# Spreading bq's sum over the partitions by a matmul, with small loads moved among the first units

**Profiler page.** One profiled execution on the slowest core, in us unless ns is written; L12 is line 12 of the kernel. 1 busy time (PEld: TensorE's weight loads), 2 busy tenths in 40 slices (PEclk: granted clock), 3 DMA queues, 4 the chain that ended last, 5 costly groups with the idle time before them and its releaser, 6 DMA issues.

```text
span 1301.1 us, 27282 instructions; the slowest of 8 cores (1275.8 to 1301.1 us)
## 1 busy us (share of the span) xinstructions
PE 1190.8 (92%) x10234; PEld 899.8 (69%) x10234; DVE 809.0 (62%) x1237; ACT 445.7 (34%) x721; POOL 218.4 (17%) x326
## 2 busy tenths in 40 slices
PE   1389989999999994999999999999999999998896
PEld 0268868888888883876666666666689985554553
DVE  0170005875767574567777888888665544897895
ACT  0001011111111110047776776677731100555456
POOL 4000011020202011000010010100000012564662
PEclk9989999999999997999999999999999999999998
DMA  9999999989899999100030030300363035667767
GB/s 81 108 163 167 169 133 168 170 142 174 137 171 142 185 143 178 29 23 14 15 79 13 14 80 12 77 15 15 64 132 76 14 64 134 205 232 217 244 228 280
DMA packets 81153, 153.19 MB, mean 118 GB/s; under 512 B 13696, under 2 KB 40704, under 8 KB 78848
## 3 DMA queue, kind: packets, MB, share of 16 engines
q0 software_dynamic: 26160, 89.26, 43.5%
q1 hardware_dynamic: 54864, 62.19, 15.9%
HBM read 193.48 MB, written 47.19 MB: 185 GB/s over the span
## 4 chain that ended last, share of the span: by engine, by line
PE 51%; DMA 26%; DVE 12%; issue 7%; ACT 1%; POOL 1%; another core or an unknown queue 0%; DVEq 0%; ACTq 0%; SPq 0%; POOLq 0%
PE pF L585 26%; DMA wqs<-wq 15%; PE pF L750 5%; PE pS L622 5%; DVE wqk L966 4%; DMA xT<-xt 4%; DMA z<-za 3%; DMA y<-yo 3%; PE pN L653 3%; DVE wr L948 3%; PE pS L637 2%; PE pF L580 2%; PE pM L771 2%; PE pN L771 2%; DVE sq L1079 1%
## 5 line engine op out<-in xcount | busy, mean ns | idle before, releaser
L585 PE MATMUL pF<-w,xT 128*128 128x256 bf16 x6656 | 778.4, 274 | 59.5 <-DMA w<-wt 33.6
L585 PEld LDWEIGHTS pF<-w,xT 128*128 128x128 bf16 x6656 | 639.6, 98 | 178.6 <-issue 100.1
L845 ACT ACTIVATE p<-pS 128x1024 bf16<-128x1024 f32 x256 | 248.1, 1021 | 172.9 <-PE pS L637 172.5
L966 DVE TENSOR_REDUCE wqk<-wqs 128x64 bf16<-128x2048 bf16 x64 | 145.0, 2282 | 184.1 <-DMA wqs<-wq 184.1
L825 ACT ACTIVATE za<-pF 128x256 bf16<-128x256 f32 x112 | 43.0, 384 | 368.2 <-PE pF L585 347.9
L948 DVE TENSOR_REDUCE wr<-w 128x64 bf16<-128x2048 bf16 x44 | 160.3, 3657 | 1.5 <-DVE w L939 0.8
L750 PE MATMUL pF<-w,xT 128*128 128x512 bf16 x512 | 125.8, 379 | 2.2 <-DMA w<-wt 2.2
L475 POOL TENSOR_TENSOR row<-tm,row 128x512 bf16<-128x512 f32 x96 | 110.7, 1155 | 97.2 <-DVE tm L1241 71.2
L917 ACT ACTIVATE yo<-row,nm,rs 128x512 f32<-128x512 bf16 x96 | 75.1, 809 | 72.3 <-DMA y<-yo 70.0
L750 PEld LDWEIGHTS pF<-w,xT 128*128 128x128 bf16 x512 | 49.8, 98 | 58.1 <-issue 3.6
L55 POOL DMA_DIRECT2D wqs<-wq x64 | 33.9, 531 | 268.5 <-DVE wqk L966 268.5
(11 more groups left out here) (120 smaller groups left out, 855.8 us busy)
## 6 DMA issues: line engine op xcount, KB each, us to landing
w<-wt POOLq DMA_DIRECT2D x64, 512.0 KB, 14.6
wqs<-wq POOLq DMA_DIRECT2D x64, 512.0 KB, 11.1
y<-yo SPq DMA_DIRECT2D x96, 256.0 KB, 3.2
xT<-xt POOLq DMA_DIRECT2D x15, 1024.0 KB, 113.6
y<-y SPq DMA_DIRECT2D x32, 256.0 KB, 3.0
z<-za SPq DMA_DIRECT2D x112, 64.0 KB, 9.5
row<-z SPq DMA_DIRECT2D x16, 448.0 KB, 5.5
z<-zo SPq DMA_DIRECT2D x96, 64.0 KB, 1.5
```

The source lines that it names most:

```text
L585: ins = te.matmul(out[:, 0:HW], xT[:, t, c, :], W[SLOT[h]][:, c, :], start=(c == 0), stop=(kind == "z" and c == NCH - 1))
L845: s_ex.inc(sc.activation(PB[n % 2][:, x * 1024:x * 1024 + 1024], pS[x], AF.Exp, scale=SCALE_Q))
L966: s_wqr.inc(v.reduce_sum(wqk[:, c, 64 * half:64 * half + 64], src, axis=AX.X))
```

**Old kernel.**

| what | us |
|---|---|
| time, median of 3 (range) | 1302.79 (1301.85 to 1305.32) |
| profiled execution: its time | 1302.67 |
| its span (slowest core, core 5) | 1301.1 |
| spans of the eight cores | 1275.8 to 1301.1 |
| TensorE matmul busy, slowest core | 1190.8 |
| VectorE busy | 809.0 |
| query units (line 622), start | 506.46 |

**Task.**

```python
q = jnp.einsum('bsD,Ddh->bsdh', x, Wq) + bq          # h: 32 heads
k = (jnp.einsum('bsD,Ddh->bsdh', x, Wk) + bk)[..., 0]
v = (jnp.einsum('bsD,Ddh->bsdh', x, Wv) + bv)[..., 0]
scores = jnp.einsum('bsdh,bse->bsde', q, k) * scale
p = jax.nn.softmax(scores, axis=-1)
...
out = jnp.broadcast_to(o[..., None], o.shape + (n_heads,))
x = layernorm(x + out)
...
y = layernorm(x + base_out + lora)
```

**Change tried.** bq's sum is no longer written to DRAM and read back to all partitions. VectorE copies it along a row of `biasqk`, a float32 matmul against the identity (128x128) puts its transpose into PSUM after unit 100, and VectorE copies that back ahead of the first q. The float32 identity, `sel`, bq and bk are loaded after the store of unit 40 and bv after that of unit 0, all of them at the start before. The first identity add waits for the bf16 identity alone. Slabs 3, 5 and 6 are loaded, and taken up by VectorE, one piece of Wq later.

```diff
-W_BEFORE = {2: 2, 3: 7, 4: 20, 5: 32, 6: 45}
+W_BEFORE = {2: 2, 3: 8, 4: 20, 5: 33, 6: 46}
...
-    scr_b = dram("scr_b", [128], F32, "Internal")
...
             @blk.sync
             def _(sy):
-                s_id.inc(sy.dma_start(idm, id_h.ap()), 16)
-                s_id.inc(sy.dma_start(idf, idf_h.ap()), 16)
-                s_id.inc(sy.dma_start(m["sel"], sel_h.ap()), 16)
-                s_bq.inc(sy.dma_start(m["bqs"], bq_d), 16)
-                s_bv.inc(sy.dma_start(m["bvc"], bv_d.unsqueeze(1)), 16)
-                sy.wait_ge(s_bqr.h, 1)
-                s_scr.inc(sy.dma_start(scr_b.unsqueeze(1), m["bqc"]), 16)
-                sy.wait_ge(s_scr.h, 16)
-                s_bqk.inc(sy.dma_start(m["biasqk"][:, 0:128],
-                                       scr_b.unsqueeze(0).to_broadcast([128, 128])), 16)
-                s_bqk.inc(sy.dma_start(m["biasqk"][:, 128:256],
-                                       bk_d.unsqueeze(0).to_broadcast([128, 128])), 16)
+                s_idm.inc(sy.dma_start(idm, id_h.ap()), 16)
...
                 for k in range(NA):
                     store_z(k)
+                    if k == 0:
+                        s_bv.inc(sy.dma_start(m["bvc"], bv_d.unsqueeze(1)), 16)
+                    if k == 40:
+                        s_id.inc(sy.dma_start(idf, idf_h.ap()), 16)
+                        s_id.inc(sy.dma_start(m["sel"], sel_h.ap()), 16)
+                        s_bq.inc(sy.dma_start(m["bqs"], bq_d), 16)
+                        s_bqk.inc(sy.dma_start(m["biasqk"][:, 128:256],
+                                               bk_d.unsqueeze(0).to_broadcast([128, 128])), 16)
...
                     if k in V_AFTER:
                         values(V_AFTER[k])
+                    if k == NA - 12:
+                        te.wait_ge(s_bqr.h, 1)
+                        te.wait_ge(s_id.h, 32)
+                        te.wait_ge(s_ve.h, 4)
+                        s_bqp.inc(te.matmul(pN[:, 0:128], m["biasqk"][:, 0:128], idf,
+                                            start=True, stop=True))
...
-                v.wait_ge(s_bq.h, 16)
-                s_bqr.inc(v.reduce_sum(m["bqc"], m["bqs"], axis=AX.X))
                 eye(0)
...
                     s_wqr.inc(v.reduce_sum(wqk[:, c, 64 * half:64 * half + 64], src, axis=AX.X))
+                    if i == 24:
+                        v.wait_ge(s_bq.h, 16)
+                        put(v.reduce_sum(m["bqc"], m["bqs"], axis=AX.X))
+                        own()
+                        s_bqr.inc(v.tensor_copy(m["biasqk"][:, 0:128],
+                                                m["bqc"].to_broadcast([128, 128])))
...
-                v.wait_ge(s_bqk.h, 32)
+                v.wait_ge(s_bqp.h, 1)
+                put(v.tensor_copy(m["biasqk"][:, 0:128], pN[:, 0:128]))
+                own()
+                v.wait_ge(s_bqk.h, 16)
+                v.wait_ge(s_id.h, 32)
                 v.wait_ge(s_wqr.h, NQP)
```

More of the change, by code:

```diff
@@ L322, in w12 @@
             return bass.AP(w12h, c * HW, [[w12n, 128], [w12n - NCH * HW, 2], [1, HW]])
-        s_id = mk("s_id"); s_bq = mk("s_bq"); s_bqr = mk("s_bqr"); s_scr = mk("s_scr")
+        s_id = mk("s_id"); s_idm = mk("s_idm"); s_bq = mk("s_bq"); s_bqr = mk("s_bqr"); s_bqp = mk("s_bqp")
         s_bqk = mk("s_bqk"); s_bv = mk("s_bv"); s_kv = mk("s_kv"); s_wv = mk("s_wv"); s_one = mk("s_one")
@@ L420, in _ @@
                 g.wait_ge(s_ve.h, 4)
-                g.wait_ge(s_id.h, 48)
+                g.wait_ge(s_id.h, 32)
                 g.wait_ge(s_qe.h, 1)
@@ L660, in turn_e @@
                     if H == 0:
-                        te.wait_ge(s_id.h, 48)
+                        te.wait_ge(s_id.h, 32)
                         te.wait_ge(s_ve.h, 4)
@@ L931, in eye @@
                     if h == 0:
-                        v.wait_ge(s_id.h, 48)
+                        v.wait_ge(s_idm.h, 16)
                     if h in (13, 14):
```

**Outcome.** Faster: a run takes 1.5% less time than it did.

| | before | after |
|---|---|---|
| time, median (range), us | 1302.58 (1301.85 to 1305.32) | 1283.20 (1279.41 to 1286.03) |
| ratio after/before, 95% interval | | 0.9853 [0.9827, 0.9879] |
| profiled span, slowest core, us | 1301.1 (core 5) | 1277.9 (core 3) |
| spans of the eight cores, us | 1275.8 to 1301.1 | 1257.9 to 1277.9 |
| second load of Wk issued, slowest core, us | 178.74 | 153.07 |

The account below looks back on a forecast made before the run. The prediction took the stream of loads to bound the kernel up to the first query unit. From 1302.8 us it took 4 us for faster opening loads and added 1 us for later slabs: 1300 us, range 1289 to 1308 us.

Parts of the forecast that it names:

- What bounds the kernel there: Up to the first query unit: bound by its loads; TensorE has slack, waiting 17.8 us for the last piece of Wq.
- That no engine waits for the store or its read back where the stage ends: Store issued at 11.80 us, read back at 34.67 us; bias needed only behind the first query unit at 506.46 us.
- The new matmul: Before the first query unit: some 0.3 us, falling into TensorE's slack, with the copy behind it under the first query unit.
- The step that failed: Opening loads, first two slices: removing small loads and round trip may speed them by 0 to 10 us, likeliest 4 us.
- Small loads and broadcasts at the start: In the first two slices: removing small loads, together with the round trip, may gain 0 to 10 us, likeliest 4 us.
- Slabs one piece later: Weight loads: slab 3 waits for the next piece buffer, 0 to 2 us lost, middle 1 us; nothing at slabs 5, 6.
- The strongest way to a slower end: Slab 3's 5.2 us delay lost in full, no gain at the start: 1308 us; chance of any slower end 0.18.

**Why the prediction was wrong.**

The main cause of the measured gain is that one store is gone: that of bq's 128 sums, 4 bytes from each partition into 512 contiguous bytes of DRAM. While it was in flight, the loads of all eight cores nearly stopped, for some 14 us: they moved 15 to 40 GB/s from 18 to 32 us (18 GB/s on the slowest core), where the kernel after moves 162 to 174 GB/s. With that store alone put back into the changed kernel the time was 1.0009 of the kernel before; with that store alone taken out of the kernel before it was 0.9859; the whole change gives 0.9853.

- **What bounds the kernel there** was right: the stream of loads. TensorE waited 17.8 us for the last piece of Wq before and 14.8 us after, and the time by which the opening loads drain earlier (25.7 us between the slowest cores, 20.6 us between the medians of the eight) came through to the end nearly whole (23.2 us of the profiled span, 19.4 us of the median time).
- **That no engine waits for the store or its read back where the stage ends** was right too, and the reading was sound that VectorE, TensorE and the bias lie off the path. The new matmul is two passes of 0.28 us with their weight loads, the copy behind it takes 0.28 us; the forecast put the matmul at 0.3 us and the copy under other work. Neither shows in the end.
- **The step that failed** is the price of taking the small loads and the store's round trip out of the opening: "Taking them out may speed the opening loads; I put 0 to 10 us on that, 4 us in the likeliest case." The place was named and the size was wrong: the median moved by 19.4 us. The forecast lumped the store with the small loads, gave no working for the 0 to 10 us, and did not ask whether the store, for which no engine waits, could hold up the loads beside it. It did: taking the store alone out of the kernel before gave a ratio of 0.9859, some 18 us. The store's own packets do not show this, as their queue has 0.8% of the DMA engines' time from 12 to 36 us; the cost is in the packets of the other loads, 0.69 us each in place of 0.36 us.
- **What could have been read before.** The page's two slices of 81 and 108 GB/s could have been priced: at the 168 GB/s of later slices, (168 - 81) / 168 and (168 - 108) / 168 of 32.5 us each are 16.8 and 11.6 us, 28.4 us together. Part of that is the start itself, which stays: after the change the first slice has 140 GB/s, 5.3 us short. That leaves 23.1 us, beside the 23.2 us by which the span became shorter. The store of 0.5 KB took 22.8 us to land where the identity, 32 KB and issued 11 us sooner, took 1.8 us. The rate of the same stretch in slices of 0.6 us would have shown the hole and its edges.
- **Small loads and broadcasts at the start** were part of the forecast gain. No part of the gain can be measured for them: with all of them at the start and the store gone, the ratio is 0.9859 [0.9828, 0.9890], against 0.9853 for the whole change.
- **Slabs one piece later** were put at 0 to 2 us lost. Slab 3 did come later behind its piece, by 6.1 us, but with the changed kernel's slabs loaded at their old pieces the ratio is 0.9863 [0.9839, 0.9888] against 0.9853 [0.9827, 0.9879]: no loss to be seen. The strongest way to a slower end, that this delay is lost in full, did not happen.

What stays open: why neighbouring 4-byte writes stop the queues. Every core runs its own store, so these runs do not tell either whether one core's store holds up another core's loads. Writing the same 128 elements 512 bytes apart costs nothing (0.9854, landing in 9.5 us against 26.1 us), which fits writes to the same stretch of memory that have to follow one another, with the loads held behind them; this was not shown, and where they queue up was not seen. Open as well is the second half of the loss in the kernel before, 83 and 133 GB/s from 32 to 65 us: the changed kernel with the store put back, which has no read back, has shorter dips and drains its loads by 170 us and not 179 us on the slowest core, and yet has the time of the kernel before within 0.3%. The two traces are from different chips, and the kernel before, which was 6.9 us faster on the second, was not traced there; how much of the 9 us is the chip's is not known.

**What to carry to other kernels.**

Don't spread a per-partition scalar through DRAM by storing 4 bytes from each partition into one contiguous row while large loads are running: here that one store of 512 bytes cost 1.5% of the time of a kernel of 1300 us. Transpose it on TensorE (two passes of 0.28 us here), or, where DRAM must be used, give each element its own 512 bytes, the one spacing that was tried. When a transfer of a few hundred bytes takes over 20 us to land, look at the rate of the other queues in slices of a microsecond around it before pricing it by its bytes.

**What the runs showed of the hardware that was not expected.**

- A store of 128 elements of 4 bytes, side by side in DRAM and run by every core, brought the loads of all eight cores down: to 9 to 17 GB/s from 12 to 23 us where it was issued at 5.03 us, and to 15 to 40 GB/s from 18 to 32 us where it was issued at 11.80 us (issue times of the slowest cores). With the same elements 512 bytes apart the slowest core kept 107 GB/s and more from 5 us on. The Trainium skill ("DMA: Bandwidth & Descriptors", section Specifications) gives 512 bytes as the least transfer for full rate and says that below it the DMA engine reads, modifies and writes. The traces agree that a small write can be dear, but size alone does not decide here: the spread store has writes of 4 bytes as well, and the kernel with it has the time of the kernel after (0.9854). No run shows the reading and modifying itself.
- The DMA share did not show the stop: it read 0.93 at 18 GB/s and 1.04 at 172 GB/s (both from 18 to 32 us). The loads' packets were recorded as 0.69 us each in place of 0.36 us, so time in which a packet is held up counts as busy.
- A load of 4 bytes to each of 128 partitions (bv, issued at 29.60 us in the kernel after, landing in 11.6 us) left the rate alone: 170 GB/s from 32 to 48 us. In these runs it was the writes to neighbouring addresses in DRAM that cost, and not this read of them.
